# Convolution stage: A loads stay on SyncE's queue, y stores go to ScalarE's, v loads go to GpSimd's

## The chip, the cores and the metric

The kernel runs on one core of one Trainium2 chip. The metric is the device time of one execution in microseconds; lower is better. The kernel before takes 3294.27 us, the median of three runs (3288.43 to 3297.01).

## The reference

One "metaformer" layer on x of 64 images, 14 by 14 positions, 512 channels, all in float32.

```python
xn = layernorm(x)                        # over the 512 channels
u = silu(xn @ Wu + bu)                   # 1024 channels
v = silu(xn @ Wv + bv)                   # 1024 channels
a = gamma_decay * small_mlp(relative positions)   # 27 x 27 offsets, 1024 channels
y[b, i, j, c] = sum over i', j' of a[i - i', j - j', c] * v[b, i', j', c]   # by FFT in the reference
x = x + (u * y) @ Wo + bo
# then an FFN: Haar transform of token pairs, its low band through
# layernorm / interpolate / fc1 / gelu / fc2, and the transform back, added to x
```

The change touches only how data moves for the line that makes y: a convolution over the 14 by 14 positions with a kernel of its own for each of 1024 channels, the same for all 64 images.

## The kernel before

The kernel has four stages, one after the other: `rel_mlp` makes the kernels a and stores them (`a_dram`); `values` makes v and stores it token by token (`v_dram`); `convolve` makes y and stores it channel by channel (`y_dram`); `groups` does the rest. Each engine runs its own list of instructions and meets the others at semaphores. `convolve` (L664) is the stage at issue.

It takes the 1024 channels in 64 chunks of 16 (`CC`). For each chunk:

- Four DMAs (`load_A`, L645) bring the relative kernels of 16 channels into A, one of two buffers.
- VectorE turns A into a Toeplitz matrix T with seven 32 by 32 block transposes (L740), also two buffers.
- TensorE multiplies (L768): 64 matmuls in float32, with v of a channel (112 rows by 64 images) as weights and T as the moving operand, in two halves (kh) of the input positions. Four PSUM banks take a chunk, four more the next one.
- ScalarE copies each bank to y, one of two buffers (L791), and two DMAs store y (`store_y`, L692).

v itself is wanted 128 channels (8 chunks, tt = 0 to 7) at a time. There are two buffers, `v_chunk0` (s = 0) and `vB1` (s = 1); while one is multiplied the other is loaded. I call 8 chunks on one buffer a block; there are 8 blocks. The load of a block is cut along the images: `load_v` (L635) issues, for one piece, 2 x 7 DMAs, one for each row of positions in each half, each of 14 partitions by 11 (or 10) images by 512 bytes. Six pieces, 84 DMAs in all, go out in the chunks tt = 1 to 6. The last block has nothing to load for a next one. The first block's v is loaded inside `values`.

All of these DMAs are issued by SyncE (SP) in one order, chunk after chunk (L697): wait for `T_ready` n - 1, the four A loads of chunk n; wait for `y_out`, the two y stores of chunk n - 2; then the 14 v loads of a piece. A queue is served in order: what stands behind a v piece is issued after it. GpSimd (POOL) only clears `vB1` at the start of the stage (L688), then has no work until the next stage. The program reserves a descriptor scratch of 1024 bytes with `dynamic_dma_scratch_size` (L1348); no DMA is issued by GpSimd.

The waits that tie the rest: DVE makes T of chunk n when A of n has landed (L734) and TensorE is through with chunk n - 2 (L736); TensorE starts chunk n when T is ready (L759), at tt = 0 also when the whole block of v has landed (L758), and each bank when ScalarE has emptied it (L763).

Of the kernel before, what the change touches and what calls it, by code (L numbers as in the profile page):

```python
# [34 lines left out]
IMAGES, SIDE = 64, 14  # L35
# [19 lines left out]
VC = P  # L55
V_PIECES = 6
FIRST_PIECES = (0, 20, 40, 58, IMAGES)
MORE_PIECES = (0, 11, 22, 33, 44, 54, IMAGES)
TROWS = ROWS_HALF + SIDE
PAD = 16  # L60
VP = ROWS_HALF * PAD
# [293 lines left out]
def values(nc, d, env):  # L355
# [3 lines left out]
    with ExitStack() as ctx:  # L359
# [50 lines left out]
        @block.sync  # L410
        def _(sp):
            def load(j, s, first):
                sp.wait_ge(normed, 2 * j + s - 1)
                sp.dma_start(x[s][:], pair_rows(d["x"], j, s)).then_inc(x_loaded[s], 16)

            def first_v(piece):
                if piece == 0:
                    sp.wait_ge(v_cleared, CLEARS)
                for s in range(2):
                    sp.wait_ge(v_stored[s], 16 * pairs_of(piece))  # L420
                load_v(sp, env, 0, 0, piece, FIRST_PIECES)

            b = d["L0_conv_bv"]
            sp.dma_start(bvb[:], bass.AP(b.tensor, 0, [[0, P], [1, D]])).then_inc(b_loaded, 16)

            def first_wu(half):

                if half:
                    sp.wait_ge(wu_lo, WU_PARTS // 2)
                src = d["L0_conv_Wu"].rearrange("(k p) n -> p k n", p=P)[:, half * EC // 2:(half + 1) * EC // 2, :]  # L430
                sp.dma_start(wu_stage, src).then_inc(wu_staged, 16)

            def first_xt():
                sp.wait_ge(wu_lo, WU_PARTS)
                for s in range(2):
                    sp.wait_ge(xt_stored[s], 16 * (GT // 2))
                load_xt(sp, env, 0, GT)

            sp.wait_ge(env.a_stored, 2 * 16 * DC)
            sp.wait_ge(env.w1_stored, 16 * LC * HID // 512)
            done = 1
            for i in range(2):
                at = before_pair(i)
                more_pairs(sp, load, done, at)
                first_v(i)
                more_pairs(sp, load, at, at + 2)
                load_A(sp, env, i, i)
                more_pairs(sp, load, at + 2, at + WU_AFTER)  # L450
                first_wu(i)
                done = at + WU_AFTER
            more_pairs(sp, load, done, done + 6)
            first_xt()
            more_pairs(sp, load, done + 6, before_pair(2))
            first_v(2)
            more_pairs(sp, load, before_pair(2), PAIRS)
            first_v(3)
# [173 lines left out]
    sp.dma_start(env.xt[:, 0:nt, :], env.xt_dram[bass.ds(g * GT, nt)].rearrange("i p c -> p i c")).then_inc(env.xt_loaded, 16)  # L632


def load_v(q, env, j, s, piece, bounds=MORE_PIECES):  # L635

    b0, b1 = bounds[piece:piece + 2]
    for kh in range(2):
        for p in range(ROWS_HALF):
            row = (kh * ROWS_HALF + p) * SIDE  # L640
            src = env.v_dram.rearrange("(b q) c -> q b c", q=POS)[row:row + SIDE, b0:b1, bass.ds((2 * j + s) * VC, VC)]
            q.dma_start(env.v[s][p * PAD:p * PAD + SIDE, kh, b0:b1, :], src).then_inc(env.v_loaded[s], 16)


def load_A(sp, env, n, par):  # L645
# [18 lines left out]
def convolve(nc, d, env):  # L664
# [3 lines left out]
    HQ = CC // 2  # L668
    BANKS = HQ // 2
    BLOCKS = 4  # L670
    PIECE_LOADS = 2 * ROWS_HALF * 16
    with ExitStack() as ctx:
        sb = lambda n, s, t=F32: ctx.enter_context(nc.sbuf_tensor(n, s, t))
        sem = lambda n: ctx.enter_context(nc.semaphore(n))
# [3 lines left out]
        y = [sb(f"yB{i}", [P, HQ, POS]) for i in range(2)]  # L678
        ps = [ctx.enter_context(nc.psum_tensor(f"psB{i}", [P, 512], F32)) for i in range(2 * BANKS)]
        y_stored = [sem(f"yB_stored{i}") for i in range(2)]  # L680
        v1_cleared, T_ready, bank_ready, y_out = sem("v1_cleared"), sem("T_ready"), sem("bank_ready"), sem("y_out")
        block = ctx.enter_context(nc.Block())

        @block.gpsimd
        def _(pool):
            for piece in range(V_PIECES):
                b0, b1 = MORE_PIECES[piece:piece + 2]
                nc.gpsimd.memset(v1[0:VP, :, b0:b1, :], 0.0).then_inc(v1_cleared, 1)  # L688

        @block.sync  # L690
        def _(sp):
            def store_y(n, par):  # L692
                for h in range(2):
                    dst = env.y_dram.rearrange("(n h q) (b p) -> n h b q p", h=2, q=HQ, p=POS)[bass.ds(n, 1), h]
                    sp.dma_start(dst.rearrange("o b q p -> (o b) q p"), y[par][h * IMAGES:(h + 1) * IMAGES]).then_inc(y_stored[par], 16)

            def chunk(j, s, tt, first, last):  # L697
                n = 2 * TPV * j + TPV * s + tt
                if not (first and n < 2):
                    sp.wait_ge(T_ready, n - 1)  # L700
                    load_A(sp, env, n, tt % 2)
                if not (first and n < 2):
                    sp.wait_ge(y_out, BANKS * (n - 1))
                    store_y(n - 2, tt % 2)
                if 1 <= tt < 1 + V_PIECES:
                    if s == 0:
                        if first:
                            sp.wait_ge(v1_cleared, tt)
                        load_v(sp, env, j, 1, tt - 1)
                    elif not last:  # L710
                        load_v(sp, env, j + 1, 0, tt - 1)

            for s in range(2):
                for tt in range(TPV):
                    chunk(0, s, tt, True, False)
            with sp.Fori(1, VCH // 2 - 1) as j:
                for s in range(2):
                    for tt in range(TPV):
                        chunk(j, s, tt, False, False)
            for s in range(2):  # L720
                for tt in range(TPV):
                    chunk(VCH // 2 - 1, s, tt, False, True)
            for n in (CHUNKS - 2, CHUNKS - 1):
                sp.wait_ge(y_out, BANKS * (n + 1))
                store_y(n, n % 2)
            for s in range(2):
                sp.wait_ge(y_stored[s], 16 * CHUNKS)

        @block.vector
        def _(dve):  # L730
# [20 lines left out]
        @block.tensor  # L751
        def _(pe):
            def chunk(j, s, tt, first):
                n = 2 * TPV * j + TPV * s + tt
                par = tt % 2
                if tt == 0:
                    early = 0 if s else len(FIRST_PIECES) - 1 - V_PIECES
                    pe.wait_ge(v_loaded[s], PIECE_LOADS * (V_PIECES * (j + 1) + early))  # L758
                pe.wait_ge(T_ready, n + 1)  # L759
                for qq in range(BANKS):  # L760
                    bank = ps[par * BANKS + qq]
                    if not (first and n < 2):
                        pe.wait_ge(y_out, BANKS * (n - 2) + qq + 1)  # L763
                    for q in (2 * qq, 2 * qq + 1):
                        for kh in range(2):
                            for h in range(2):
                                c = h * HQ + q
                                mm = nc.tensor.matmul(bank[h * IMAGES:(h + 1) * IMAGES, (q % 2) * POS:(q % 2 + 1) * POS],  # L768
                                                      v[s][0:VP, kh, :, tt * CC + c],
                                                      T[par][0:VP, c, kh * HALF:kh * HALF + POS],  # L770
                                                      start=(kh == 0), stop=(kh == 1))
                    mm.then_inc(bank_ready, 1)

            for s in range(2):
                for tt in range(TPV):
                    chunk(0, s, tt, True)
            with pe.Fori(1, VCH // 2) as j:
                for s in range(2):
                    for tt in range(TPV):
                        chunk(j, s, tt, False)  # L780

        @block.scalar
        def _(act):
            def chunk(j, s, tt, first):
                n = 2 * TPV * j + TPV * s + tt
                par = tt % 2
                if not (first and n < 2):
                    act.wait_ge(y_stored[par], 32 * (TPV * j + TPV // 2 * s + tt // 2))
                for qq in range(BANKS):
                    act.wait_ge(bank_ready, BANKS * n + qq + 1)  # L790
                    nc.scalar.copy(y[par][:, 2 * qq:2 * qq + 2, ::-1],  # L791
                                   ps[par * BANKS + qq][:, 0:2 * POS].rearrange("p (q n) -> p q n", q=2)).then_inc(y_out, 1)

            for s in range(2):
                for tt in range(TPV):
                    chunk(0, s, tt, True)
            with act.Fori(1, VCH // 2) as j:
                for s in range(2):
                    for tt in range(TPV):
                        chunk(j, s, tt, False)  # L800


def groups(nc, d, env):
# [550 lines left out]
```

## Time and profile before

| | |
|---|---|
| median of three runs | 3294.27 us |
| the profiled execution, its own time | 3296.5 us |
| its span in the profile | 3294.7 us |
| TensorE busy in the span | 88% |
| convolution stage, from first T to the start of the next stage | 799 to 1533.7 us |
| TensorE's granted clock in that stage, as a share of full | 0.78 |
| mean busy share of the 16 DMA engines in that stage | 0.78 |

PE is TensorE, DVE VectorE, ACT ScalarE, POOL GpSimd, SP SyncE; SPq is SyncE's sequencer, which issues DMAs. L768 is line 768 of the kernel. A view of waits gives, for an engine and a line, how long it idled just before and whose work ended that. A view of windows gives busy microseconds of each engine in a stretch.

### The profile page before, as it was taken

How to read it: one execution, taken by the hardware profiler on the slowest of the kernel's cores; microseconds unless marked ns; L12 is line 12 of the kernel's file. 1: busy time of each engine (PE TensorE's matmuls, PEld its weight loads, DVE VectorE, ACT ScalarE, POOL GpSimd, SP SyncE). 2: the span in 40 equal slices, each digit the busy share in tenths (PEclk: the TensorE clock that was granted, in tenths of full speed). 3: DMA queues.
4: the chain of work that ended last, by engine and by line, in shares of the span. 5: the costliest groups of instructions: out<-in, count | busy, mean ns of one | idle time of the engine just before them, and what ended most of it. 6: DMA issues, size and time to landing. Idle time of an engine off the chain costs nothing.

```text
span 3294.7 us, 51262 instructions
## 1 busy us (share of the span) xinstructions
PE 2896.4 (88%) x17050; PEld 2447.8 (74%) x17050; DVE 1948.8 (59%) x3798; ACT 1012.0 (31%) x1901; POOL 346.1 (11%) x303
## 2 busy tenths in 40 slices
PE   8899999997655565667999999999999999999998
PEld 6678778786544444556788888888888888888888
DVE  3465565554453444455766676666676666766664
ACT  5233333332111111113243333343333433333433
POOL 2021010112000000000111111111111111111111
PEclk9999999998777777778999999999999999999997
DMA  3444645556887767786311212112212112122110
GB/s 121 160 156 174 180 181 171 193 187 146 166 168 158 157 155 156 158 168 191 107 65 65 99 67 86 67 64 75 91 64 89 64 64 99 67 81 72 64 63 22
DMA packets 299118, 385.13 MB, mean 117 GB/s; under 512 B 25474, under 2 KB 195202, under 8 KB 298251
## 3 DMA queue, kind: packets, MB, share of 16 engines
q1 hardware_dynamic: 270794, 306.75, 35.1%
q10 hardware_dynamic: 28224, 77.08, 6.1%
q8 instruction: 60, 0.98, 0.1%
q14 instruction: 40, 0.32, 0.0%
HBM read 221.20 MB, written 162.53 MB: 116 GB/s over the span
## 4 chain that ended last, share of the span: by engine, by line
PE 38%; DVE 10%; issue 3%; POOL 1%; ACT 1%; DMA 1%; DVEq 0%; ACTq 0%; POOLq 0%
PE work L977 19%; PE acc L977 10%; PE ffn L977 9%; DVE zh L1214 3%; DVE u L1211 2%; DVE s L1160 2%; DVE r L1156 2%; POOL s L946 1%; DVE zl L1216 1%; ACT u L1098 1%; PE ffn L1002 0%; DMA x<-w_scratch 0%; DVE r L1162 0%; DMA x<-in_L_conv_Wo 0%; DMA x<-in_fc_wT 0%
## 5 line engine op out<-in xcount | busy, mean ns | idle before, releaser
L740 DVE STREAM_TRANSPOSE T<-A 128x672 f32<-128x672 f32 x448 | 347.3, 842 | 384.9 <-DMA A<-rel_kernel 343.1
L1098 ACT ACTIVATE u<-work,bu 128x512 f32<-128x512 f32 (+1 forms) x200 | 136.1, 681 | 840.2 <-PE work L977 837.4
L768 PE MATMUL psB<-T,v_chunk 112*64 112x196 f32 x2048 | 233.4, 400 | 161.1 <-DVE T L740 156.7
L1246 DVE TENSOR_TENSOR hl<-hf,hh 128x256 fp32r<-128x256 f32 (+1 forms) x400 | 168.2, 421 | 326.1 <-ACT hh L1118 326.1
L768 PEld LDWEIGHTS psB<-T,v_chunk 112*64 112x64 f32 x2048 | 195.0, 201 | 199.5 <-issue 138.6
L768 PE MATMUL psB<-T,vB 112*64 112x196 f32 x2048 | 220.4, 384 | 125.3 <-DVE T L740 125.3
L977 PE MATMUL work<-xth,wu_hi 128*128 128x512 f32 (+1 forms) x800 | 313.2, 391 | 13.1 <-DVE xtl L1143 13.1
L977 PE MATMUL acc<-wo_hi,zh 128*128 128x512 f32 x784 | 314.4, 401 | 10.5 <-DVE zl L1216 10.4
L570 PE MATMUL psVA<-wv_hi,xthA 128*128 128x512 f32 x784 | 321.7, 410 | 0.0
L570 PE MATMUL psVA<-wv_lo,xthA 128*128 128x512 f32 x784 | 313.2, 400 | 0.0
L570 PE MATMUL psVA<-wv_hi,xtlA 128*128 128x512 f32 x784 | 313.1, 399 | 0.0
L791 ACT COPY yB<-psB 128x392 f32<-128x392 f32 x256 | 124.6, 487 | 612.8 <-PE psB L768 608.9
L977 PE MATMUL work<-xth,wu_lo 128*128 128x512 f32 (+1 forms) x800 | 312.2, 390 | 0.0
L977 PE MATMUL work<-xtl,wu_hi 128*128 128x512 f32 (+1 forms) x800 | 312.1, 390 | 0.0
L977 PE MATMUL acc<-wo_hi,zl 128*128 128x512 f32 x784 | 310.3, 396 | 0.0
L977 PE MATMUL acc<-wo_lo,zh 128*128 128x512 f32 x784 | 309.8, 395 | 0.0
L768 PEld LDWEIGHTS psB<-T,vB 112*64 112x64 f32 x2048 | 188.7, 198 | 156.4 <-issue 93.0
L1211 DVE TENSOR_TENSOR u<-u,y 128x256 f32<-128x256 f32 x392 | 191.2, 488 | 178.9 <-ACT u L1098 177.6
L1118 ACT ACTIVATE hf<-work,b 128x256 f32<-128x256 f32 (+1 forms) x400 | 188.5, 471 | 244.4 <-PE work L977 237.4
L977 PE MATMUL work<-llh,w_hi 128*128 128x256 f32 (+1 forms) x800 | 227.7, 285 | 2.2 <-DVE lll L1232 2.2
L977 PE MATMUL work<-lll,w_hi 128*128 128x256 f32 (+1 forms) x800 | 228.7, 286 | 0.0
L977 PE MATMUL work<-llh,w_lo 128*128 128x256 f32 (+1 forms) x800 | 228.3, 285 | 0.0
(133 smaller groups left out, 5701.7 us busy)
## 6 DMA issues: line engine op xcount, KB each, us to landing
v_scratch<-vA ACTq DMA_DIRECT2D x98, 512.0 KB, 2.6
y_scratch<-yB SPq DMA_DIRECT2D x128, 392.0 KB, 5.0
y<-y_scratch SPq DMA_DIRECT2D x192, 256.0 KB, 5.1
xA<-in_x SPq DMA_DIRECT2D x98, 256.0 KB, 2.7
xt_scratch<-xtA ACTq DMA_DIRECT2D x98, 256.0 KB, 2.0
xt<-xt_scratch SPq DMA_DIRECT2D x24, 1024.0 KB, 7.0
x<-in_x SPq DMA_DIRECT2D x24, 1024.0 KB, 5.0
out<-r SPq DMA_DIRECT2D x24, 1024.0 KB, 5.0
```

The source lines that it names most:

```text
L570: mm = nc.tensor.matmul(psV[s][n][:], a[:, k * P:(k + 1) * P], b[:, k, n * 512:(n + 1) * 512], start=(k == 0 and i == 0), stop=(k == EC - ...
L740: tr = nc.vector.transpose(turned[:, :, jj], windows)
L768: mm = nc.tensor.matmul(bank[h * IMAGES:(h + 1) * IMAGES, (q % 2) * POS:(q % 2 + 1) * POS], v[s][0:VP, kh, :, tt * CC + c], T[par][0:VP, c ...
L791: nc.scalar.copy(y[par][:, 2 * qq:2 * qq + 2, ::-1], ps[par * BANKS + qq][:, 0:2 * POS].rearrange("p (q n) -> p q n", q=2)).then_inc(y_out, 1)
L977: mm = nc.tensor.matmul(out, a[p], b[q], start=(first and i == 0), stop=(last and i == 2))
L1098: nc.scalar.activation(u[:, m % 2, 0:n], work[m % 2][:, 0:n], ACT.Silu, bias=bu[:, m:m + 1]).then_inc(u_ready, 1)
L1118: nc.scalar.activation(dst, work[m % 2][:, 0:pairs], ACT.Gelu, bias=b1[:, m:m + 1]).then_inc(h_act, 1)
L1156: nc.vector.tensor_scalar(result[:, i, :], x1[:, i, :], mv[:, i, 0:1], rstd[:, i:i + 1], ALU.subtract, ALU.mult).then_inc(xn2_ready, 1)
L1160: nc.vector.tensor_tensor(s[:, i, :], even_odd[:, :, 0], even_odd[:, :, 1], ALU.add).then_inc(s_ready, 1)
L1211: nc.vector.tensor_tensor(z.rearrange("c (e p) -> c e p", e=2), z.rearrange("c (e p) -> c e p", e=2), y[:, m % YR, c].rearrange("c (p e) - ...
L1214: nc.vector.tensor_copy(zh[:, m % 2, c], z).then_inc(zh_ready, 1)
L1246: nc.vector.tensor_tensor(hl[:, m % HR, 0:pairs], hf[:, m % 2, 0:pairs], hh[:, m % HR, 0:pairs].bitcast(F32), ALU.subtract).then_inc(hl_re ...
```

## The change

In `convolve`:

- SP keeps only the A loads.
- ScalarE issues the two y stores of a chunk itself, after its four copies of that chunk, and no longer two chunks later. It waits for all stores at the end of the stage.
- GpSimd issues the v loads. They are cut anew: 3 image ranges (22, 21, 21 images) by 2 halves are six pieces of seven DMAs, each of 14 partitions by 22 (or 21) images by 512 bytes: 42 DMAs a block for 84. A piece waits until TensorE is through with chunk n - 2 (in the very first block, until its part of `vB1` is cleared).
- v loads after the first block count on semaphores of their own (`v_more`). GpSimd's six clears of `vB1` follow the new pieces.
- The loads of the first block of v, in `values`, stay on SP with the same sizes and order.

```diff
-MORE_PIECES = (0, 11, 22, 33, 44, 54, IMAGES)
+MORE_PIECES = (0, 22, 43, IMAGES)
...
-                load_v(sp, env, 0, 0, piece, FIRST_PIECES)
+                for kh in range(2):
+                    load_v(sp, env, 0, 0, kh, *FIRST_PIECES[piece:piece + 2], env.v_loaded[0])
...
+def load_v(q, env, j, s, kh, b0, b1, done):
+
+    for p in range(ROWS_HALF):
+        row = (kh * ROWS_HALF + p) * SIDE
+        src = env.v_dram.rearrange("(b q) c -> q b c", q=POS)[row:row + SIDE, b0:b1, bass.ds((2 * j + s) * VC, VC)]
+        q.dma_start(env.v[s][p * PAD:p * PAD + SIDE, kh, b0:b1, :], src).then_inc(done, 16)
...
+    PIECES = [(kh, b0, b1) for b0, b1 in zip(MORE_PIECES[:-1], MORE_PIECES[1:]) for kh in range(2)]
...
         @block.gpsimd
         def _(pool):
+            def chunk(j, s, tt, first, last):
+                n = 2 * TPV * j + TPV * s + tt
+                if not 1 <= tt < 1 + V_PIECES:
+                    return
+                if s == 0:
+                    if first:
+                        pool.wait_ge(v1_cleared, tt)
+                    else:
+                        pool.wait_ge(bank_ready, BANKS * (n - 1))
+                    load_v(pool, env, j, 1, *PIECES[tt - 1], v_more[1])
+                elif not last:
+                    pool.wait_ge(bank_ready, BANKS * (n - 1))
+                    load_v(pool, env, j + 1, 0, *PIECES[tt - 1], v_more[0])
+
+            for kh, b0, b1 in PIECES:
+                nc.gpsimd.memset(v1[0:VP, kh, b0:b1, :], 0.0).then_inc(v1_cleared, 1)
...
         @block.sync
         def _(sp):
...
-            def chunk(j, s, tt, first, last):
+            def chunk(j, s, tt, first):
                 n = 2 * TPV * j + TPV * s + tt
                 if not (first and n < 2):
                     sp.wait_ge(T_ready, n - 1)
                     load_A(sp, env, n, tt % 2)
-                if not (first and n < 2):
-                    sp.wait_ge(y_out, BANKS * (n - 1))
-                    store_y(n - 2, tt % 2)
-                if 1 <= tt < 1 + V_PIECES:
...
-                        load_v(sp, env, j, 1, tt - 1)
-                    elif not last:
-                        load_v(sp, env, j + 1, 0, tt - 1)
...
         @block.tensor
...
+                    if first and s == 0:
+                        pe.wait_ge(v_loaded[0], PIECE_LOADS * FIRST_LOADS)
+                    else:
+                        pe.wait_ge(v_more[s], PIECE_LOADS * V_PIECES * (j + s))
...
         @block.scalar
...
+                act.wait_ge(y_out, BANKS * (n + 1))
+                store_y(n, par)
...
+            for s in range(2):
+                act.wait_ge(y_stored[s], 16 * CHUNKS)
```

## Rows read from the trace of the kernel before

**Rows 1.** The page: its head, busy time, and DMA share in 40 slices.

```profile
span 3294.7 us, 51262 instructions
PE 2896.4 (88%) x17050; PEld 2447.8 (74%) x17050; DVE 1948.8 (59%) x3798; ACT 1012.0 (31%) x1901; POOL 346.1 (11%) x303
DMA  3444645556887767786311212112212112122110
```

**Rows 2.** Windows: start:end, length, busy us (instructions) by engine, clock, DMA share, GB/s.

```profile
985.00:1082.00 97.00, 57.99 (x492) 47.44 (x490) 42.11 (x55) 15.03 (x31) 0.00 (x0) 0.75 0.75 159
1373.00:1470.00 97.00, 62.61 (x552) 52.44 (x550) 46.57 (x61) 16.54 (x34) 0.00 (x0) 0.79 0.82 165
1470.00:1533.70 63.70, 49.94 (x530) 45.75 (x526) 37.94 (x49) 16.54 (x34) 0.00 (x0) 0.89 0.62 143
799.00:1533.70 734.70, 452.95 (x4096) 383.56 (x4096) 347.31 (x448) 124.57 (x256) 13.96 (x6) 0.78 0.78 158
```

**Rows 3.** Waits of the stage (800 to 1533 us): total us, times, longest; last SP's.

```profile
DVE T L740 <- DMA A<-rel_kernel: 343.1, 48, 12.1
PE psB L768 <- DVE T L740: 282.0, 52, 17.9
...
SPq L695 <- ACT yB L791: 54.7, 15, 6.7
```

**Rows 4.** Timeline of SP's queue: the stage's first DMAs, then a steady chunk.

```profile
802.12 6.07 SPq L642 DMA_DIRECT2D vB<-v_scratch  x14
808.24 1.77 SPq L651 DMA_DIRECT2D A<-rel_kernel  x4
813.99 1.40 SPq L695 DMA_DIRECT2D y_scratch<-yB  x2
...
1025.98 9.96 SPq L642 DMA_DIRECT2D vB<-v_scratch  x14
1036.14 3.16 SPq L651 DMA_DIRECT2D A<-rel_kernel  x4
1039.54 1.43 SPq L695 DMA_DIRECT2D y_scratch<-yB  x2
```

**Rows 5.** Timeline of DVE and PE in steady chunks; brackets hold the idle time before.

```profile
1026.97 5.43 DVE L740 STREAM_TRANSPOSE T<-A 128x672 f32<-128x672 f32 x7 [8.39 <-DMA A<-rel_kernel]
1074.32 8.28 PE L768 MATMUL psB<-T,v_chunk 112*64 112x196 f32 x64 [5.73 <-DVE T L740]
1088.21 5.60 PE L768 MATMUL psB<-T,vB 112*64 112x196 f32 x64 [0.30 <-DVE T L740]
```

**Rows 6.** Timeline: the first chunk's matmuls, the last block's first, two of its transposes.

```profile
805.65 13.11 PE L768 MATMUL psB<-T,v_chunk 112*64 112x196 f32 x128 [17.86 <-DVE T L740]
...
1471.26 5.49 PE L768 MATMUL psB<-T,vB 112*64 112x196 f32 x64
1479.31 5.44 DVE L740 STREAM_TRANSPOSE T<-A 128x672 f32<-128x672 f32 x7 [2.40 <-DMA A<-rel_kernel]
1501.83 10.75 DVE L740 STREAM_TRANSPOSE T<-A 128x672 f32<-128x672 f32 x14 [4.20 <-DMA A<-rel_kernel]
```

**Rows 7.** Windows with the DMA engines at their fullest (columns as in rows 2).

```profile
800.00:850.00 50.00, 28.04 (x270) 24.80 (x272) 27.07 (x35) 7.79 (x16) 13.61 (x6) 0.74 0.90 153
900.00:950.00 50.00, 24.07 (x224) 20.22 (x220) 19.71 (x26) 7.30 (x15) 0.00 (x0) 0.76 1.02 176
```

**Rows 8.** By line, ns min/median/max: v issue; landing of A; y issue and landing.

```profile
L642 SPq DMA_DIRECT2D vB<-v_scratch x336: 316/398/1745, 802.1 to 1451.6; - x168
...
DMA to landing us min/median/max: 1.8/2.9/6.1
...
L695 SPq DMA_DIRECT2D y_scratch<-yB x128: 595/618/2237, 814.0 to 1528.3; - x128
...
DMA to landing us min/median/max: 4.0/5.0/8.4
```

**Rows 9.** DMA issues: KB each, median us to landing; and GpSimd's only work in the stage.

```profile
A<-rel_kernel SPq DMA_DIRECT2D x256, 74.5 KB, 2.9
...
799.65 13.96 POOL L688 MEMSET vB<- 112x2816 f32 x6 [27.00 <-POOLq L359]
```

**Rows 10.** ScalarE's copies by line, ns min/median/max.

```profile
L791 ACT COPY yB<-psB x256: 486/486/493, 808.6 to 1527.1; 128x392 f32<-128x392 f32 x128
```

More of the change, by code:

```diff
@@ L632, in load_xt @@
     sp.dma_start(env.xt[:, 0:nt, :], env.xt_dram[bass.ds(g * GT, nt)].rearrange("i p c -> p i c")).then_inc(env.xt_loaded, 16)
[L635 to L642, printed above, removed]
+def load_v(q, env, j, s, kh, b0, b1, done):
[3 more added lines that the diff above has]
+        q.dma_start(env.v[s][p * PAD:p * PAD + SIDE, kh, b0:b1, :], src).then_inc(done, 16)
 def load_A(sp, env, n, par):
@@ L670, in convolve @@
     BLOCKS = 4
-    PIECE_LOADS = 2 * ROWS_HALF * 16
+    PIECE_LOADS = ROWS_HALF * 16
+    FIRST_LOADS = 2 * (len(FIRST_PIECES) - 1)
+    PIECES = [(kh, b0, b1) for b0, b1 in zip(MORE_PIECES[:-1], MORE_PIECES[1:]) for kh in range(2)]
     with ExitStack() as ctx:
@@ L680, in convolve @@
         y_stored = [sem(f"yB_stored{i}") for i in range(2)]
+        v_more = [sem(f"v_more{i}") for i in range(2)]
         v1_cleared, T_ready, bank_ready, y_out = sem("v1_cleared"), sem("T_ready"), sem("bank_ready"), sem("y_out")
@@ L685, in _ @@
         def _(pool):
-            for piece in range(V_PIECES):
-                b0, b1 = MORE_PIECES[piece:piece + 2]
-                nc.gpsimd.memset(v1[0:VP, :, b0:b1, :], 0.0).then_inc(v1_cleared, 1)
+            def chunk(j, s, tt, first, last):
[14 more added lines that the diff above has]
+            for s in range(2):
+                for tt in range(TPV):
+                    chunk(0, s, tt, True, False)
+            with pool.Fori(1, VCH // 2 - 1) as j:
+                for s in range(2):
+                    for tt in range(TPV):
+                        chunk(j, s, tt, False, False)
+            chunk_last = VCH // 2 - 1
+            for tt in range(TPV):
+                chunk(chunk_last, 0, tt, False, True)
         @block.sync
         def _(sp):
[L692 to L695, printed above, removed]
-            def chunk(j, s, tt, first, last):
+            def chunk(j, s, tt, first):
                 n = 2 * TPV * j + TPV * s + tt
@@ L701, in chunk @@
                     load_A(sp, env, n, tt % 2)
-                if not (first and n < 2):
-                    sp.wait_ge(y_out, BANKS * (n - 1))
-                    store_y(n - 2, tt % 2)
-                if 1 <= tt < 1 + V_PIECES:
-                    if s == 0:
-                        if first:
-                            sp.wait_ge(v1_cleared, tt)
-                        load_v(sp, env, j, 1, tt - 1)
-                    elif not last:
-                        load_v(sp, env, j + 1, 0, tt - 1)
             for s in range(2):
                 for tt in range(TPV):
-                    chunk(0, s, tt, True, False)
-            with sp.Fori(1, VCH // 2 - 1) as j:
+                    chunk(0, s, tt, True)
+            with sp.Fori(1, VCH // 2) as j:
                 for s in range(2):
                     for tt in range(TPV):
[L719 to L727, printed above, removed]
+                        chunk(j, s, tt, False)
         @block.vector
@@ L756, in chunk @@
                 if tt == 0:
-                    early = 0 if s else len(FIRST_PIECES) - 1 - V_PIECES
-                    pe.wait_ge(v_loaded[s], PIECE_LOADS * (V_PIECES * (j + 1) + early))
+                    if first and s == 0:
+                        pe.wait_ge(v_loaded[0], PIECE_LOADS * FIRST_LOADS)
+                    else:
+                        pe.wait_ge(v_more[s], PIECE_LOADS * V_PIECES * (j + s))
                 pe.wait_ge(T_ready, n + 1)
@@ L783, in _, with store_y @@
         def _(act):
+            def store_y(n, par):
+                for h in range(2):
+                    dst = env.y_dram.rearrange("(n h q) (b p) -> n h b q p", h=2, q=HQ, p=POS)[bass.ds(n, 1), h]
+                    act.dma_start(dst.rearrange("o b q p -> (o b) q p"), y[par][h * IMAGES:(h + 1) * IMAGES]).then_inc(y_stored[par], 16)
             def chunk(j, s, tt, first):
@@ L800, in _ @@
                         chunk(j, s, tt, False)
+            for s in range(2):
+                act.wait_ge(y_stored[s], 16 * CHUNKS)
 def groups(nc, d, env):
```

## The prediction

> **What bounds the kernel now.** I read the page first: TensorE is busy 88% of a span of 3294.7 us, but the DMA row is at 6 to 8 tenths in slices 11 to 18, and only there [rows 1]. That is the convolution. By the windows it runs from 799 to 1533.7 us, 734.7 us, with TensorE busy 453, DVE 347, ACT 125 and the DMA engines 0.78 on average [rows 2]. No compute engine fills it, so next come the waits: DVE stood 343.1 us before T until a load of A had landed, TensorE 282.0 us until T was made [rows 3]. So in a steady chunk A is late. The timeline of SP's queue says why: 14 v loads take 9.96 us to issue, the four A loads behind them 3.16, the two y stores 1.43, and the next v piece follows [rows 4]; that is 14.6 us in a row, and DVE's transposes (5.43 us) come after 8.39 us of idling, TensorE's 64 matmuls (8.28 us at the lower clock, 5.60 at full) after 5.73 [rows 5]. SP is the one that is never idle.
>
> Two things are mixed in SP's 14.6 us. When the DMA engines were idle the same instructions took 6.07 + 1.77 + 1.40 = 9.2 us [rows 4]. The 4 to 5 us on top is SP held back by DMA engines that have not drained. So taking the issue apart helps only as far as the engines have room: 0.75 busy in a block of 97 us is 72.8 us of full work, 0.82 in another is 79.5 [rows 2].
>
> My unit is the block of 8 chunks. Seven blocks load v for a next one: from 805.65 to 1471.26 us, 665.6 us, or 95.1 each [rows 6]. The last block loads none and takes 1533.7 - 1471.3 = 62.4 us.
>
> **The change, part by part.**
>
> *A on a queue of its own.* SP's work per chunk falls to four A loads, 1.77 us. A of chunk n is asked for when T of n - 2 is made, and lands 2.9 us (1.8 to 6.1) after its issue [rows 8]; T of n - 1 takes DVE 5.4 us in that time. 1.77 + 2.9 = 4.7 < 5.4, so DVE's 343.1 us before A go wherever A lands near its median, and at the longest landing 1.77 + 6.1 - 5.4 = 2.5 us a chunk stay. What is late next is one of three: TensorE with DVE, the DMA engines, or the v loads.
>
> *TensorE with DVE.* At full clock a chunk costs 5.6 us, at the lower 8.3 to 8.6. Eight chunks are 45 to 69 us: under the 95.1 now, so the clock costs nothing unless the block falls under 69.
>
> *The DMA engines.* Same bytes. 73 to 80 us of full work per block; the highest shares seen are 0.90 and 1.02 over 50 us [rows 7]. At 0.90 the lower gives 72.8 / 0.90 = 81 us, the upper at 1.0 gives 80; the best case is 72.8 / 1.02 = 71.
>
> [...]
>
> *v loads on GpSimd.* The trace has no DMA issued by GpSimd, so this price is unknown, and it decides. 42 loads a block for 84, each of twice the bytes, 154 KB. They must be through in one block, or TensorE waits at the next tt = 0. Low bound: SP's median issue, 0.398 us [rows 8], 42 x 0.4 = 17 us, hidden. An instruction of GpSimd can be dear: a clear takes 13.96 / 6 = 2.33 us [rows 9], which would give 98 us. High bound: if the queue keeps few loads in flight it pays their landing. I assume two in flight, since the scratch for descriptors is small (L1348). A (74.5 KB) lands in 2.9 us, y (392 KB) in 5.0 [rows 8, 9]; by size a v load of 154 KB lands at 2.9 + 2.1 x 79.5 / 317.5 = 3.4. Two every 3.4 + 0.4 us is 1.9 us a load, 80 us a block. One at a time would be 3.8 x 42 = 160 us; two at y's worst landing (8.4) 4.4 x 42 = 185. Issuing more freely it is hidden. I take 1.9 us, as the rows of landing are nearest to what such a queue does: 80 us. Nothing gained below zero: GpSimd has nothing else in this stage.
>
> [...]
>
> *y stores on ScalarE.* Two issues of 0.618 us and four copies of 0.486 us [rows 8, 10] are 3.2 us of a chunk of 10; at the longest issue (2.237) 6.4. Behind the stores on ACT stand the copies of the next chunk, whose first bank is full only 0.7 us or more later; TensorE needs that bank again two chunks on. Cost 0; if stores took 6 us more each, TensorE would stand. The new wait of ACT on its own last copy is some tenths, the stores land in 5.0 us and the buffer is wanted two chunks later, about 20 us: 0. SP's 54.7 us before the stores [rows 3] go. At the stage's end the last store goes out 1 us sooner.
>
> *Rest.* First-block loads in `values`, peeled loops, clears cut otherwise: same work, 0 (at most the 14 us of clears that start the stage, beside v loads that have 80 us of room).
>
> *Sum.* A v-loading block is bound by engines at 81 and GpSimd's queue at 80, which don't always meet; I take 82. 7 x (95.1 - 82) = 92. The last block: A no longer goes out behind y; DVE idled 2.40 and 4.20 us there in two of its eight chunks [rows 6]; I take 5. Together 97. From the profiled execution's own 3296.5 us (its span and 1.8 around it) that is 3199.5; the median shown is 2.2 lower, so **3197 us**.
>
> **The rivals.**
>
> *Free flow.* GpSimd issues quickly and DMA packets run faster once they don't come in bursts. Then a block goes to about 70 us (the 71 above; TensorE at its lower clock 69): 7 x 25 + 8 = 183 saved, 3111. For it: 6.07 us for 14 v loads into idle engines. Against: shares of 0.75 and more already, and a price for GpSimd's descriptors.
>
> *The engines are the bound already.* Bursts of 0.90 and 1.02 in the windows [rows 7] moved 153 and 176 GB/s against 158 over the stage. If more overlap only lengthens each packet, a block stays at 93 to 95: 0 to 15 us saved, 3287. Against it: SP's issue alone makes 9.2 us of 14.6, and between the bursts the engines have room. [...]
>
> *GpSimd's queue becomes the bound, slower than before.* Place: TensorE's wait at tt = 0 for `v_more`. It decides from 95.1 / 42 = 2.26 us per load upward. At 2.7 us (two in flight at y's 5.0 landing and 0.4 issue) a block is 113: 7 x 18 - 5 = +123, 3417; at 2.33, the clear's price, +14, 3310. At 3.8, one in flight, +450. For it: a load of 308 runs of 512 bytes from GpSimd is more work than any row of it shows, and its landing is stretched when y and A share the engines. Against: twice the bytes per load, half the loads.
>
> **How the numbers follow.** Forecast 0.40 (3150 to 3250), free flow 0.16, engines bound 0.15, GpSimd bound 0.29. The range from 3110 to 3370 should hold the time 8 times in 10: under it some 0.06, over it 0.13. A difference of 0.3% (10 us) is what a measurement can tell from none. Faster: 0.40 + 0.16 and half of the third, 0.64; same: the other half, 0.08; slower: 0.28.
>
> **What would show it.** Right: the A loads' wait before DVE falls from 343 us to under 60; blocks of 75 to 88 us; DMA share near 0.9; GpSimd's queue almost always issuing, near 1.9 us per load. Free flow: GpSimd idle between pieces, blocks near 70. Engines bound: blocks as before, landings of A well over 5 us. GpSimd bound: TensorE waits tens of microseconds once a block, at tt = 0, and then runs chunks fast. What makes me wrong above all is the price of one load on GpSimd; each 0.1 us over 1.95 costs 4.2 us a block, 29 us in all.

## The result, and the profile after

The changed kernel takes **3521.52 us** (3517.62 to 3525.83, four runs) against 3295.64 for the kernel before: ratio 1.069, 95% interval 1.066 to 1.071. It is 226 us slower. I had forecast 3197 us, faster.

The loss is all in the convolution. First and last matmuls of its blocks, by line:

```profile
L772 PE MATMUL psB<-T,v_chunk x2048: 327/329/594, 803.1 to 1631.1; 112*64 112x196 f32 x187
L772 PE MATMUL psB<-T,vB x2048: 327/329/594, 941.7 to 1754.8; 112*64 112x196 f32 x187
```

The stage's matmuls run from 803.1 to 1754.8 us, where they ran from 805.7 to 1527. The seven blocks that load v for the next take 128.6 us on average (from 803.1 to 1703.4, over 7), where they took 95.1 [rows 6]: 7 x 33.5 = 235 us more. The last block, which loads nothing, takes 51.7 us to its last matmul for 55.8.

Windows of the changed kernel (columns as in rows 2): the whole stage, a stretch in which TensorE waits, and one in which it runs.

```profile
797.00:1761.00 964.00, 382.66 (x4096) 354.81 (x4096) 345.08 (x448) 122.75 (x256) 199.74 (x300) 0.70 0.57 120
1160.00:1190.00 30.00, 0.00 (x0) 0.00 (x0) 0.00 (x0) 0.00 (x0) 6.38 (x10) 0.50 0.29 53
1197.00:1240.00 43.00, 37.47 (x404) 34.90 (x406) 28.70 (x38) 11.44 (x24) 8.73 (x14) 0.92 0.85 172
```

The DMA engines are busy 0.57 for 0.78 [rows 2]. For tens of microseconds in every block nothing runs at all but GpSimd's loads, with the DMA engines at 0.29 and 53 GB/s. The waits of the stage (800 to 1700 us) say for what; the last row is GpSimd's own idling before its loads, which no semaphore explains:

```profile
PE psB L772 <- DMA vB<-v_scratch: 233.6, 3, 84.2
PE psB L772 <- DMA v_chunk<-v_scratch: 222.3, 3, 77.3
PEld psB L772 <- DMA vB<-v_scratch: 84.5, 1, 84.5
DVE T L742 <- DMA A<-rel_kernel: 56.9, 22, 5.1
...
POOL vB L641 <- issue: 383.8, 81, 8.8
```

DVE's wait for A, 343.1 us before [rows 3], is 56.9: the part of the change that was meant to free A did so. In its place TensorE waits once a block, for 70 to 85 us, until v is there. GpSimd's timeline in the quiet stretch shows how v comes:

```profile
1169.24 1.29 POOL L641 DMA_DIRECT2D vB<-v_scratch  x2 [4.41 <-issue]
1174.97 1.36 POOL L641 DMA_DIRECT2D vB<-v_scratch  x2 [4.44 <-issue]
...
1186.19 1.29 POOL L641 DMA_DIRECT2D vB<-v_scratch  x2 [3.95 <-issue]
1191.57 1.28 POOL L641 DMA_DIRECT2D vB<-v_scratch  x2 [4.09 <-issue]
1197.13 1.26 POOL L641 DMA_DIRECT2D v_chunk<-v_scratch  x2 [4.28 <-issue]
```

Two loads are issued in 1.3 us, 0.64 each, then the queue stands for 4 to 4.6 us and issues the next two. The times at which the loads land say what ends the standing: every one of the 146 pairs that follow another in the stage goes out 0.33 to 0.35 us after the second load of the pair before has landed. The landing of the first load alone lets nothing out. A pair costs 5.6 us though nothing else uses the DMA engines; with y and A beside it, up to 9 us. 42 loads are 21 pairs: 21 x 5.6 = 118 us in the quiet, 128.6 as measured, with 6.1 us a pair. TensorE starts the next block at 1197.00, when the last load has landed:

```profile
1197.00 8.17 PE L772 MATMUL psB<-T,vB 112*64 112x196 f32 x76 [78.67 <-DMA vB<-v_scratch]
```

Landing, by line (L641 is GpSimd's v loads):

```profile
DMA to landing us min/median/max: 3.7/4.5/9.1
```

### The profile page after: what moved, and what is told of

It reads as the page before. It is cut to its first block, busy times and chain, and to the rows that moved or that the text cites. A ratio compares the mean times of both kernels' runs of the same rounds, so it can differ in the third digit from the quotient of the medians.

```text
span 3524.1 us, 50874 instructions
## 1 busy us (share of the span) xinstructions
PE 2826.8 (80%) x17050; PEld 2419.5 (69%) x17050; DVE 1946.0 (55%) x3798; ACT 1009.2 (29%) x1901; POOL 531.8 (15%) x597
## 4 chain that ended last, share of the span: by engine, by line
PE 35%; DVE 9%; issue 3%; POOL 1%; ACT 1%; DMA 1%; DVEq 0%; ACTq 0%; POOLq 0%
PE work L990 18%; PE acc L990 10%; PE ffn L990 8%; DVE zh L1227 3%; DVE u L1224 2%; DVE s L1173 2%; DVE r L1169 1%; POOL s L959 1%; DVE zl L1229 1%; ACT u L1111 0%; PE ffn L1015 0%; DMA x<-w_scratch 0%; DVE r L1175 0%; DMA x<-in_L_conv_Wo 0%; DMA x<-in_fc_wT 0%
## 5 line engine op out<-in xcount | busy, mean ns | idle before, releaser
L772 PE MATMUL psB<-T,vB 112*64 112x196 f32 x2048 | 189.4, 348 | 324.8 <-DMA vB<-v_scratch 305.5
L772 PEld LDWEIGHTS psB<-T,vB 112*64 112x64 f32 x2048 | 176.1, 191 | 338.1 <-issue 235.7
L772 PE MATMUL psB<-T,v_chunk 112*64 112x196 f32 x2048 | 193.3, 353 | 262.4 <-DMA v_chunk<-v_scratch 222.3
L772 PEld LDWEIGHTS psB<-T,v_chunk 112*64 112x64 f32 x2048 | 178.7, 192 | 277.1 <-issue 259.6
```

## The experiments

The question after this result: is the pair a matter of room for descriptors (theory A), of GpSimd's own work per load (B), or of the DMA engines (C)? And what was there to win with the queues taken apart?

**Room for descriptors, up.** Two kernels, each with one number changed from the changed kernel.

```diff
-    nc = bacc.Bacc("TRN2", ..., dynamic_dma_scratch_size=1024)
+    nc = bacc.Bacc("TRN2", ..., dynamic_dma_scratch_size=1152)   # the other: 1536
```

> The changed kernel with the descriptor scratch at 1152 bytes for 1024, nothing else. Theory A (room for descriptors: two v loads in flight, the third waits until one has drained; pairs are issued every 5.6 us, 2.8 us a load): 1152 bytes would hold three loads, so about 5.6 / 3 = 1.9 us a load, 78 us a block, stage bound near 80 to 85: time 3521 - 7 x (127 - 83) = about 3215 us, 3180 to 3290. Theory B (GpSimd needs 2.8 us of its own work per load, whatever is in flight): 3521 us, unchanged within 10. Theory C (the DMA engines themselves are the limit, v loads merely wait for bandwidth): unchanged too, with landings growing from 4.4 to 6 us or more.

> The changed kernel with the descriptor scratch at 1536 bytes. Theory A: four loads in flight, 5.6 / 4 = 1.4 us a load if the DMA engines allow it, 59 us a block, so GpSimd's queue is no longer the bound and the DMA engines or the A loads are: 3130 to 3210 us, GpSimd idle between pieces. Theory B and C: 3521 us.

Measured: 3316.99 us at 1152 bytes (ratio to before 1.006, 1.004 to 1.009), 3323.80 at 1536 (1.008, 1.007 to 1.010). GpSimd's timelines, first with 1152:

```profile
1182.26 2.00 POOL L641 DMA_DIRECT2D v_chunk<-v_scratch  x3 [4.34 <-issue]
1188.72 1.91 POOL L641 DMA_DIRECT2D v_chunk<-v_scratch  x3 [4.47 <-issue]
```

and with 1536:

```profile
1133.32 2.51 POOL L641 DMA_DIRECT2D v_chunk<-v_scratch  x4 [6.31 <-issue]
1143.80 2.62 POOL L641 DMA_DIRECT2D v_chunk<-v_scratch  x4 [7.97 <-issue]
```

The batch is three, then four loads. So the scratch sets how many are in flight; theories B and C fall, as 128 bytes more give back 205 of 226 us. But a load costs 2.4 us in both (blocks of 99.7 and 99.0 us, over 42), not the 1.9 and 1.4 expected of A, and both times lie above the ranges given. A batch of three takes 6.7 us at the median, one of four 8.9. A landing takes 3.7 to 9.1 us with two in flight, 4.5 at the median, and as much (4.5) with three, but 5.7 with four. At 1152 bytes the next batch still waits for the whole of the one before: it goes out 0.35 us after the last load has landed. All 98 batches at 1152 bytes are threes; at 1536, 67 of 80 are fours and the rest are smaller. I tried no scratch above 1536 bytes.

**Room for descriptors, down.** The same line at 512.

> The changed kernel with the scratch at 512 bytes for 1024. [...] If a batch costs its issue (0.64 us a load), its transfer and a part that doesn't depend on its size, then from two, three and four loads a batch (5.7, 6.5 to 7.5, 9.2 us) one load should cost 4.0 to 4.8 us: 170 to 200 us a block, time 3521 + 7 x 57 = about 3900, 3820 to 4020. If the part of fixed size were nought, one load would cost 2.9 us and the time stay at 3521.

Measured: 3930.86 us (ratio 1.193, 1.189 to 1.198), inside the range given; blocks of 184.7 us.

```profile
1103.62 0.65 POOL L641 DMA_DIRECT2D v_chunk<-v_scratch  x1 [3.39 <-issue]
1107.59 0.64 POOL L641 DMA_DIRECT2D v_chunk<-v_scratch  x1 [3.32 <-issue]
```

One load at a time, 4.0 us each in the quiet. One, two and three loads take 4.0, 5.6 and 6.0 to 6.5 us there: as an estimate from these, some 2.5 to 3 us that come with every batch and 1.0 to 1.6 for each load, 0.64 of it the issue. The first part lies in a landing that nothing overlaps: here each load goes out 0.3 us after the one before has landed, and a landing takes 3.8 us at the median, the issue included. The change pays that part 21 times a block.

**Smaller loads.** The changed kernel, scratch at 1024, each load cut in two.

```diff
+            def halves(j, s, kh, b0, b1, done):
+                load_v(pool, env, j, s, kh, b0, b0 + 11, done)
+                load_v(pool, env, j, s, kh, b0 + 11, b1, done)
```

> The changed kernel (scratch 1024) with each v load of GpSimd cut in two along the images: 84 loads of 11 or 10 images a block for 42, the same bytes. Theory A1 (the scratch holds a number of descriptors, one for each image and one more per load): 64 / 12 = five loads in flight for two, 55 images in a batch for 44; batches of five, each about 5 x 0.5 + 4.5 = 7 us, 17 of them a block: 118 us a block, 3460 us or so. Theory A2 (two loads in flight whatever their size): 42 batches of 1.1 + 3.8 = 4.9 us, 206 us a block, about 4080 us.

Measured: 3410.62 us (1.036, 1.033 to 1.038), blocks of 111.6 us.

```profile
1127.84 3.11 POOL L641 DMA_DIRECT2D vB<-v_scratch  x5 [2.46 <-issue]
1133.72 3.07 POOL L641 DMA_DIRECT2D vB<-v_scratch  x5 [2.77 <-issue]
```

Batches of five, as A1 expects, and blocks 6 us shorter than it gave: what fills the scratch grows with the images of a load; it is no fixed number of loads. No run shows the 64 of A1, nor its one more for each load, by themselves. In fourteen batches five loads of 10 images went out, with a sixth of 10 left for the next batch. If the room grows with the scratch, the batches bound it, as an estimate. By images alone six are 60 and don't fit at 1024 bytes, while three loads of 22, 66 images, fit at 1152: the room at 1024 is at least 66 x 1024 / 1152 = 58.7 and under 60. With one more for each load six are 66 and three 69: at least 61.3 and under 66. Both counts are possible. 84 small loads are faster here than 42 large ones, since a batch of five brings up to 55 images and one of two 44 (2 x 22), and a batch costs 5.6 to 5.9 us either way.

**One part of the change alone: y stores on ScalarE.** The kernel before, `store_y` moved to ScalarE after its copies, and SP's v loads made to wait for `bank_ready` where they had stood behind the stores' wait.

```diff
-                if not (first and n < 2):
-                    sp.wait_ge(y_out, BANKS * (n - 1))
-                    store_y(n - 2, tt % 2)
...
+                act.wait_ge(y_out, BANKS * (n + 1))
+                store_y(n, par)
```

> The kernel before with only the y stores moved to ScalarE's queue; A and the 84 v loads a block stay on SP. If SP's order was what bounded the kernel before (14.6 us of issue a chunk, 1.4 of it the stores), the chunk falls by 1.4 to 2 us in six of eight: 9 to 12 us a block, about 3220 us. If the DMA engines bounded it: 3285 to 3296.

Measured: 3234.46 us (0.981, 0.980 to 0.983), blocks 7.5 us shorter where 9 to 12 were expected. The order on SP bounded, as in the first case. The stores also go out some two chunks earlier here; this run doesn't part that from the shorter list of SP.

**One part alone: 42 loads for 84, all on SP.**

```diff
-MORE_PIECES = (0, 11, 22, 33, 44, 54, IMAGES)
+MORE_PIECES = (0, 22, 43, IMAGES)
...
-                        load_v(sp, env, j, 1, tt - 1)
+                        load_v(sp, env, j, 1, *PIECES[tt - 1], v_loaded[1])
```

> The kernel before with only the cut of the v loads changed, 42 for 84, the same bytes, all on SP. Same question as the run above with the y stores still in SP's order: issue-bound about 3170 to 3200, drain-bound 3285 to 3300.

Measured: 3218.20 us (0.977, 0.975 to 0.979), between the two answers. A piece of SP's timeline and the window from 1000 to 1200 us:

```profile
1076.15 6.76 SPq L641 DMA_DIRECT2D v_chunk<-v_scratch  x7
1083.11 2.51 SPq L650 DMA_DIRECT2D A<-rel_kernel  x4
1085.87 1.42 SPq L695 DMA_DIRECT2D y_scratch<-yB  x2
...
1000.00:1200.00 200.00, 132.47 (x1198) 112.67 (x1197) 98.77 (x128) 36.44 (x75) 0.00 (x0) 0.81 0.95 182
```

The same bytes are issued in 6.8 us for about 10 [rows 4], and the engines move 182 GB/s at a share of 0.95, for 159 at 0.75 [rows 2]. My prediction gave this edit no gain of its own.

**Both parts, two queues.** The diffs of the last two together.

> As the run with only y on ScalarE, and the v loads cut in 42 a block for 84, seven for 14 behind each chunk's A loads; all on SP. If SP's issue (0.4 us a load when the engines are idle) bounds, seven loads fewer a chunk save up to 3 us in six of eight chunks: 3234 - 7 x 18 = about 3110. If the drain of the same bytes ahead of the A loads bounds, nothing: 3225 to 3245.

Measured: 3189.11 us (0.968, 0.966 to 0.970). That is between the two answers again. Of the 60 and 75 us that the parts give alone, each against the kernel before measured with it, 104 arrive together. A still stands behind v: DVE waits 237 us for it.

**Only the A loads moved.** The kernel before, with A on GpSimd.

```diff
-                if not (first and n < 2):
-                    sp.wait_ge(T_ready, n - 1)
-                    load_A(sp, env, n, tt % 2)
...
         @block.gpsimd
...
+            def chunk(j, s, tt, first):
+                n = 2 * TPV * j + TPV * s + tt
+                if not (first and n < 2):
+                    pool.wait_ge(T_ready, n - 1)
+                    load_A(pool, env, n, tt % 2, A_more)
```

> The kernel before with only the A loads moved, from SP to GpSimd; SP keeps the 84 v loads a block and the y stores in the old order. If A standing behind v was the whole of the trouble, blocks fall to 70 to 80 us and the time to 3110 to 3180. SP still issues 84 loads and 16 stores a block, at 0.4 and 0.62 us 44 us, in practice 85 (10 us of v loads and 1.4 of stores in six of eight chunks): if that paces the stores and through them the chunks, 3200 to 3240.

Measured: 3155.39 us (0.957, 0.955 to 0.959), blocks of 76.1 us, as the first answer has it. Its waits (800 to 1400 us) show what is late next, the buffer of y, whose stores still stand behind v on SP; TensorE also waits for v, 69 us over the seven blocks:

```profile
ACT yB L806 <- DMA y_scratch<-yB: 389.9, 49, 13.6
DVE T L755 <- PE psB L783: 182.0, 28, 15.1
```

**The three queues with the roles of SP and GpSimd exchanged.** From the changed kernel: GpSimd issues A, SP the 42 v loads, ScalarE y. The scratch stays at 1024.

```diff
         @block.gpsimd
         def _(pool):
...
+                    pool.wait_ge(T_ready, n - 1)
+                    load_A(pool, env, n, tt % 2, A_more)
...
         @block.sync
         def _(sp):
...
-                    load_A(sp, env, n, tt % 2)
+                        sp.wait_ge(bank_ready, BANKS * (n - 1))
+                    load_v(sp, env, j, 1, *PIECES[tt - 1], v_more[1])
```

> Scratch at 1024 bytes, three queues as in the changed kernel, but GpSimd issues the A loads (four a chunk, few descriptors each) and SP the 42 v loads a block, paced as GpSimd's were. Theory A: the A loads fit the scratch and land with a latency like that of the v loads (4 to 5 us); the v loads run freely: blocks of 75 to 85 us, 3150 to 3230 us in all. Theory C: blocks no shorter than the 95 us of the kernel before, 3280 or more. If each DMA on GpSimd costs 2.8 us whatever its size (theory B per load), four A loads take 11 us a chunk, 90 us a block: about 3260.

Measured: **3098.28 us** (0.941, 0.939 to 0.942), 196 us faster than before and the fastest of all. That is 52 us below the range of theory A, and theories B and C fall. Its blocks take 66.5 us, less than the 71 that I took for the best case. The window of its stage, its waits (800 to 1700 us) and its landings:

```profile
799.00:1330.00 531.00, 402.06 (x4096) 362.93 (x4096) 345.90 (x449) 117.82 (x258) 137.22 (x255) 0.86 1.01 219
```

```profile
ACT yB L804 <- DMA y_scratch<-yB: 196.8, 35, 13.2
DVE T L746 <- DMA A<-rel_kernel: 140.9, 36, 15.9
```

```profile
y_scratch<-yB ACTq DMA_DIRECT2D x128, 392.0 KB, 9.2
A<-rel_kernel POOLq DMA_DIRECT2D x248, 74.5 KB, 6.3
```

The DMA engines are at 1.01 and move 219 GB/s for 158. Landings are longer: y 9.2 us for 5.0, A 6.3 for 2.9 [rows 8, 9]. I read this as the DMA engines being the bound now; no run here tests it. GpSimd's queue is not the bound: from 800 to 1300 us it waits 326 us for T before its A loads and stands only 28 us with no cause named.

**The same with no DMA on GpSimd.** ScalarE issues A and y, SP the v loads.

```diff
+                if not (last and s == 1 and tt >= TPV - 2):
+                    act.wait_ge(T_ready, n + 1)
+                    load_A(act, env, n + 2, par)
```

> No DMA on GpSimd: ScalarE issues the A loads of chunk n + 2 (before its copies of chunk n, when T of n is made) and the y stores; SP issues the 42 v loads a block alone. If what helps is only that A doesn't stand behind v, this is as fast as GpSimd issuing the A loads, 3098 within 25; hardware queues land faster (2.9 us against 6.3), which may give 20 us more. But A now stands behind the y stores of the chunk before on ACT's queue: if that delay (3 us of stores) counts, 3110 to 3170.

Measured: 3156.13 us (0.957, 0.954 to 0.960), the second answer: with a third queue the kernel is 58 us faster, even if that queue is GpSimd's. Not all of it need be the queue, as ScalarE now also waits for T before its copies (60 us in the stage). A lands in 7.4 us here, not sooner than GpSimd's 6.3; the 2.9 that I set against it was SP's in the kernel before. That it stands behind the y stores would explain this; it was not tested apart.

**Still fewer loads.** The fastest kernel with 28 loads a block of 32 images. They go out in four of the eight chunks, where the 42 go out in six.

```diff
-V_PIECES = 6
+V_PIECES = 4
-MORE_PIECES = (0, 22, 43, IMAGES)
+MORE_PIECES = (0, 32, IMAGES)
```

> The fastest so far (A on GpSimd, v on SP, y on ScalarE; 3098) with the v loads cut in 28 a block for 42: 32 images each, in four slots. If the count of loads still costs, 3060 to 3090; if the DMA engines' work on the same 512-byte runs is all that is left (their share is 1.07 in this stage), 3098 within 12.

Measured: 3132.34 us (0.950, 0.948 to 0.952), which neither answer had: 34 us slower than with 42. The window from 1000 to 1200 us, first with 42 loads and then with 28, and the landings with 28:

```profile
1000.00:1200.00 200.00, 156.14 (x1587) 141.02 (x1586) 132.38 (x173) 45.77 (x100) 47.78 (x96) 0.88 1.07 239
1000.00:1200.00 200.00, 135.44 (x1314) 119.60 (x1316) 116.29 (x151) 36.95 (x85) 43.23 (x87) 0.80 1.09 205
```

```profile
y_scratch<-yB ACTq DMA_DIRECT2D x128, 392.0 KB, 12.7
A<-rel_kernel POOLq DMA_DIRECT2D x248, 74.5 KB, 8.2
```

A and y land later, and the engines move 205 GB/s for 239 at about the same share. Either the larger v loads crowd out the others, or the same bytes asked for in four chunks do; the run changes both, and I did not test them apart.

All runs together (block: mean of the seven that load v, from the first matmul of each):

| A loads | v loads, count | y stores | scratch | block, us | time, us |
|---|---|---|---|---|---|
| SP | SP, 84 | SP | 1024 (before) | 95.1 | 3294 |
| SP | GpSimd, 42 | ScalarE | 512 | 184.7 | 3931 |
| SP | GpSimd, 42 | ScalarE | 1024 (the change) | 128.6 | 3522 |
| SP | GpSimd, 84 | ScalarE | 1024 | 111.6 | 3411 |
| SP | GpSimd, 42 | ScalarE | 1152 | 99.7 | 3317 |
| SP | GpSimd, 42 | ScalarE | 1536 | 99.0 | 3324 |
| SP | SP, 84 | ScalarE | 1024 | 87.6 | 3234 |
| SP | SP, 42 | SP | 1024 | 83.8 | 3218 |
| SP | SP, 42 | ScalarE | 1024 | 81.8 | 3189 |
| GpSimd | SP, 84 | SP | 1024 | 76.1 | 3155 |
| ScalarE | SP, 42 | ScalarE | 1024 | 76.7 | 3156 |
| GpSimd | SP, 28 | ScalarE | 1024 | 75.4 | 3132 |
| GpSimd | SP, 42 | ScalarE | 1024 | 66.5 | 3098 |

## Why the prediction was wrong

**What bounds before: right.** A stood behind v on SP; moving A alone takes 138 us off, moving y alone 60. Only "SP is the one that is never idle" goes too far: it waited 54.7 us for y [rows 3].

**The step that failed: "v loads on GpSimd", 1.9 us a load, 80 us a block.** Measured 3.06 us and 128.6. The mechanism of the term was right: two loads in flight, and a pair that pays one issue and one landing, 3.4 + 0.4 = 3.8 us. That it was two and not one or many was an assumption from a small scratch, which the runs bore out. Its sizes were wrong; a pair takes 6.1 us on average:

- The landing. I put 3.4 us by size between two rows of SP's queue. It is 4.5 us at the median of all loads and 3.7 at the least, and for the second load of a pair, on which the next pair waits, 5.1 on average: 1.7 us too little, the largest part.
- The issue. I took SP's 0.4 us; on GpSimd a load takes 0.63.
- A part that I left out: the 0.34 us from that landing to the next issue.

Together 5.1 + 0.63 + 0.34 = 6.1. The other streams are not the main cause, as a pair still takes 5.6 us in the quiet.

The price of this term alone: 128.6 - 82 = 46.6 us a block, 326 us in all, which is the distance from 3197 to 3522.

**The rival was right in its place and mechanism.** TensorE waits at tt = 0 for `v_more`, once a block. At its 2.7 us a load I priced 3417 us; its rule of 29 us for each 0.1 us over 1.95 gives 3197 + 322 = 3519 for 3.06 us. I gave it 0.29 and the forecast 0.40, and I ended the range at 3370, under the time of my own rival. With a price that no row showed and bounds from 17 to 185 us a block, the range had to hold that case.

**DVE's wait for A: right in number, partly by luck.** Under 60 us expected, 56.9 measured. But A lands in 4.0 us at the median, not 2.9, and by my own sum 1.77 + 4.0 is over the 5.4 that DVE takes. Behind TensorE's waits for v DVE stood 470 us for TensorE, and a late A costs nothing there; in the fastest kernel, without those waits, DVE waits 140.9 us for A. **y stores on ScalarE: right at 0.** ScalarE's issue is 0.626 us at the median and its waits for a y buffer come to 31.5 us, beside TensorE's 540 for v.

**The engines: wrong, hidden by the first.** I divided 73 to 80 us of engine work by a share of 0.9 to 1.02 and got 71 to 81 us. The windows of the seven loading blocks, for the kernel before, for 42 loads on SP and for the fastest kernel:

```profile
805.65:1471.26 665.61, 404.26 (x3585) 339.04 (x3587) 303.78 (x392) 108.51 (x223) 7.96 (x4) 0.77 0.80 160
808.60:1395.00 586.40, 391.27 (x3583) 334.28 (x3584) 303.57 (x392) 108.36 (x223) 8.02 (x4) 0.81 0.95 182
807.40:1272.90 465.50, 356.23 (x3586) 319.82 (x3588) 302.36 (x392) 102.12 (x224) 119.23 (x228) 0.86 1.07 229
```

Share times length is 76, 80 and 71 us a block for the same bytes: the busy time of the engines is no fixed amount of work. And 1.02 was no ceiling, as whole blocks run at 1.07. So share alone gives no floor.

Taking the queues apart pays in this kernel although the landings grow (in the fastest kernel A 6.3 us for 2.9 and y 9.2 for 5.0 [rows 8]): moving A alone saves 138 us, and with 42 loads on SP the three queues save 120 us against one (3218 to 3098). The order of the queue is what the waits name: DVE's 343.1 us before A are 54.7 in the run that moves A alone.

**The cut into larger loads: missed.** Priced at nothing; 75 us faster alone.

## What to carry to other kernels

When a queue that the profile of the kernel before does not show takes over a stream, size its batch first: how many of its loads the scratch holds at once (here one, two, three and mostly four v loads at 512, 1024, 1152 and 1536 bytes). Each batch costs a landing that nothing overlaps (in the changed kernel 5.1 us on average for the second load of a pair). Here it paid to give GpSimd the loads that need little of its scratch (at 1024 bytes up to eight A loads are in flight in the fastest kernel, and never more than two v loads in the changed one), though they were the urgent ones, and to leave the v loads on SP; what is urgent should stand behind nothing in its own queue. And let the range hold every rival whose price rests on a number that no row shows.

## What the runs showed of the hardware

- GpSimd's queue with its scratch full refills in whole batches: one load at 512 bytes, two at 1024, three at 1152, mostly four at 1536 (five half-size loads at 1024). At 512, 1024 and 1152 bytes every next batch goes out 0.30 to 0.36 us after the last load of the one before has landed. A batch of one, two, three such loads takes 4.0, 5.6, 6.0 to 6.5 us with all else idle. What a landing of 3.5 us at the least is made of the runs don't tell.
- Issuing one v load of 147 to 154 KB costs GpSimd 0.63 us, and one of half the size 0.60.
- For the same bytes on SP's queue, 42 loads for 84 raised the rate over the loading blocks from 160 to 182 GB/s; with A and y on queues of their own it is 229.
- The DMA share can stand above 1.0 for whole blocks, and it does not tell the rate: 1.07 with 239 GB/s and 1.09 with 205, from 1000 to 1200 us of the kernels with 42 and 28 loads (3098 and 3132 us).
